# Eight query and key projections as fp32r products, x loaded tile by tile, and unread products of ones

## What was changed

The unread products ahead of the first transposes read a tile of ones that VectorE sets, instead of GpSimd's identity, and there are 10 instead of 8. x comes as three transfers: tile 0, tile 1 on another queue, and the second batch behind tile 0. In the steps 4 to 9, 12 and 13 queries and keys are made as three fp32r products: GpSimd splits three quarters of their weights (`split_projection`, into memory that parts of the experts' second layer take later), VectorE splits the transposed x (`split_xa`). In the loop's steps with `k` = 1 to 4 a piece of values is made ahead of the projections; the second projection for `k` = 1 to 3 goes to the values' bank and waits for their copy. The splits of the experts' weights move in GpSimd's program, and the last piece of values moves from `k` = 3 to 4.

```diff
@@ -129,6 +132,9 @@
         hid_lo = sb("hid_lo", [P, 4, 2, S], F32R)
+        warm = sims[:, 0, 0:P]
         def expert(n):
             return n if n < E else (n - E + PLAIN) % E
...
@@ -170,8 +176,14 @@
         bank_first = [bank_m, bank[3]]
+        QK_PARTS = [0, 2, 3]
+        PARTED = (4, 5, 6, 7, 8, 9, 12, 13)
+        SECOND = (5, 7, 9)
         def proj_bank(s):
-            return bank_x if s == 1 else bank_proj
+            return bank_x if s == 1 else bank_m if s in SECOND else bank_proj
         def unit_bank(u):
             return bank[u % 5] if u < FIVE_BANKS else bank[u % 4]
...
@@ -302,7 +319,7 @@
                     sp.wait_ge(elo_ready, e - NW + 1)
                 sp.dma_start(w1raw[:, e % NW], W1[e]).then_inc(ld_w1[e], 16)
-            sp.dma_start(xr[:, 0:QT], x_t[:, 0:QT]).then_inc(ld_x[0], 16)
+            sp.dma_start(xr[:, 0], x_t[:, 0]).then_inc(ld_first[0], 16)
             for n in range(len(WPIECES)):
                 piece(n)
             first_layer(0)
...
@@ -355,6 +372,15 @@
                 nc.gpsimd.tensor_scalar(wqkv[:, 0, first:first + count], wqkv[:, 0, first:first + count], SCALE, 1.0,
                                         ALU.mult, ALU.mult).then_inc(wq_scaled, 1)
+            def split_projection(n):
+                j = QK_PARTS[n]
+                pool.wait_ge(wq_scaled, 1 if j == 0 else 3)
+                pool.wait_ge(ld_w[2 if j == 0 else 7], 16)
+                w = wqkv[:, 0:2, j * S:(j + 1) * S]
+                nc.gpsimd.tensor_copy(wqk_hi[:, n], w).then_inc(proj_hi_ready, 1)
+                pool.wait_ge(proj_hi_ready, n + 1)
+                nc.gpsimd.tensor_tensor(wqk_lo[:, n], w, wqk_hi[:, n].bitcast(F32), ALU.subtract).then_inc(proj_lo_ready, 1)
             def split_hi(e):
                 pool.wait_ge(ld_w1[e], 16)
                 nc.gpsimd.tensor_copy(w1hi[:, e], w1raw[:, e % NW]).then_inc(ehi_ready, 1)
...
@@ -406,6 +432,9 @@
             def split_second(j):
                 e = PARTS[j]
                 pool.wait_ge(ld_w2[e], 16)
+                if j == 0:
+                    pool.wait_ge(proj_psum, max(PARTED) + 1)
                 if j == 3:
                     pool.wait_ge(proj_psum, STEPS)
                     pool.wait_ge(v_psum, len(VPIECES))
...
@@ -449,8 +478,12 @@
             scale_queries(1)
             nc.gpsimd.iota(iota_k[:, :], [[1, K]], base=0, channel_multiplier=0,
                            allow_small_or_imprecise_dtypes=True).then_inc(iota_ready, 1)
+            split_projection(0)
             scale_queries(2)
+            split_projection(1)
+            FIRST_LAYERS = [(0,), (1, 2), (3, 4), (5, 6), (7,), (), (), ()]
             for k in range(TWOS):
                 u = 4 * k
                 if k == 4:
...
@@ -459,13 +492,14 @@
                 normalise(u + 1)
                 normalise(u + 2)
                 normalise(u + 3)
-                if 2 * k < E:
-                    split_hi(2 * k)
-                    split_lo(2 * k)
-                    split_hi(2 * k + 1)
-                    split_lo(2 * k + 1)
+                if k == 0:
+                    pool.wait_ge(norm_ready, QT * 2)
+                    split_projection(2)
+                for e in FIRST_LAYERS[k]:
+                    split_hi(e)
+                    split_lo(e)
                 if k == 4:
-                    split_second(0)
                     root(2)
                 if k == 5:
                     offset_exponential(0)
...
@@ -475,6 +509,7 @@
                 if k == 6:
                     sigmoid(0)
                     sigmoid(1)
+                    split_second(0)
                 if k == 7:
                     root(3)
...
@@ -510,7 +545,10 @@
         @block.scalar
         def _(act):
-            act.dma_start(xr[:, QT:TT], x_t[:, QT:TT]).then_inc(ld_x[1], 16)
+            act.dma_start(xr[:, 1], x_t[:, 1]).then_inc(ld_first[1], 16)
+            act.wait_ge(ld_first[0], 16)
+            act.dma_start(xr[:, QT:TT], x_t[:, QT:TT]).then_inc(ld_second, 16)
             def copy_first(t):
                 act.wait_ge(xT_first, t + 1)
...
@@ -590,11 +628,11 @@
             for k in range(TWOS):
                 u = 4 * k
                 exponentials(u)
+                if k == 1:
+                    copy_xaT(1)
                 exponentials(u + 1)
                 if k == 0:
                     copy_v(1)
-                if k == 1:
-                    copy_xaT(1)
                 if k == 5:
                     copy_x2nT(0)
                 exponentials(u + 2)
...
@@ -633,7 +671,7 @@
             def keep_busy(count):
                 for _ in range(count):
-                    nc.tensor.matmul(bank_o[:, 0:P], ident[:, :], ident[:, :], start=True, stop=True)
+                    nc.tensor.matmul(bank_o[:, 0:P], warm, warm, start=True, stop=True)
             def values_copied(n):
                 if n < 2:
...
@@ -672,7 +710,7 @@
                 elif n in (5, 6):
                     pe.wait_ge(ctxT_ready, n - 4)
                 elif n == 7:
-                    values_copied(6)
+                    pe.wait_ge(b1_ready, 1)
                 nc.tensor.matmul(v_bank(n)[:, 0:HALF], xaT[:, t * P:(t + 1) * P], wqkv[:, 2, h2 * HALF:(h2 + 1) * HALF],
                                  start=True, stop=True).then_inc(v_psum, 1)
...
@@ -688,8 +726,22 @@
                 else:
                     pe.wait_ge(wq_scaled, 3)
                     pe.wait_ge(ld_w[7], 16)
-                if s >= 2:
+                if s in SECOND:
+                    values_copied((s + 3) // 2)
+                elif s >= 2:
                     pe.wait_ge(qk_ready, s)
+                if s in PARTED:
+                    n, cols, tok = QK_PARTS.index(j // 2), slice(j % 2 * P, (j % 2 + 1) * P), slice(b * S, (b + 1) * S)
+                    pe.wait_ge(proj_lo_ready, n + 1)
+                    pe.wait_ge(xa_split, b + 1)
+                    for a in range(2):
+                        dst = proj_bank(s)[:, a * S:(a + 1) * S]
+                        nc.tensor.matmul(dst, wqk_hi[:, n, a, cols], xThi[:, tok], start=True, stop=False)
+                        nc.tensor.matmul(dst, wqk_hi[:, n, a, cols], xTlo[:, tok], start=False, stop=False)
+                        last = nc.tensor.matmul(dst, wqk_lo[:, n, a, cols], xThi[:, tok], start=False, stop=True)
+                    last.then_inc(proj_psum, 1)
+                    return
                 for a in range(2):
                     last = nc.tensor.matmul(proj_bank(s)[:, a * S:(a + 1) * S], wqkv[:, a, j * P:(j + 1) * P],
                                             xaT[:, b * S:(b + 1) * S], start=True, stop=True)
...
@@ -736,7 +788,7 @@
                 if first == 0:
                     if b == 0:
-                        pe.wait_ge(b1_ready, 1)
+                        values_copied(7)
                         pe.wait_ge(ld_wo, 16)
                     else:
                         pe.wait_ge(x2_ready, b)
...
@@ -751,17 +803,14 @@
             def turn_context(b):
                 pe.wait_ge(ld_ctx, 16)
-                if b == 0:
-                    values_copied(4)
-                else:
-                    values_copied(5)
+                pe.wait_ge(qk_ready, SECOND[b] + 1)
                 for c in range(KT):
                     last = nc.tensor.transpose(bank_m[:, c * P:(c + 1) * P], ctx_sb[:, b * KT + c], ident[:, :])
                 last.then_inc(ctxT_psum, 1)
             def turn_b1():
                 pe.wait_ge(ld_b1, 16)
-                values_copied(7)
+                pe.wait_ge(qk_ready, SECOND[2] + 1)
                 nc.tensor.transpose(bank_m[:, 0:CH], b1r[:, :], ident[0:CH, 0:CH]).then_inc(b1T_psum, 1)
             def similarity(t):
...
@@ -909,8 +958,9 @@
                     if n == NE - 1 or g == QT - 1:
                         last.then_inc(eo_psum, 1)
+            pe.wait_ge(warm_ready, 1)
+            keep_busy(10)
             pe.wait_ge(identity_ready, 1)
-            keep_busy(8)
             turn_first(0)
             keep_busy(1)
             turn_first(1)
...
@@ -921,20 +971,22 @@
                 s, u = 2 * k, 4 * k
                 scores(s)
                 scores(s + 1)
+                if k == 1:
+                    turn_tiles(1, xn)
                 if k == 0:
                     project_v(1)
                     project_v(2)
                 else:
                     attend(s - 2)
                     attend(s - 1)
-                if k == 1:
-                    turn_tiles(1, xn)
                 if k == 5:
                     turn_tiles(2, xn)
+                if 1 <= k <= 4:
+                    project_v(k + 3)
                 if k < 7:
                     project(s + 2)
-                if k < 4:
-                    project_v(k + 3)
+                if k == 0:
+                    project_v(3)
                 if k == 4:
                     project_out(0, 0, PAIRS)
                 if k == 5:
...
@@ -944,8 +996,6 @@
                     aggregate(0)
```

(43 more changed lines are left out.)

## The computation

```python
def attn(inputs, w_qkv, w_o):
    proj = jnp.einsum('bpv,havn->bhapn', inputs, w_qkv)
    q, k, v = proj[:, :, 0], proj[:, :, 1], proj[:, :, 2]
    scores = jnp.einsum('bhqn,bhkn->bhqk', q, k) / jnp.sqrt(64.0)
    out = jnp.einsum('bhqk,bhkn->bhqn', jax.nn.softmax(scores, axis=-1), v)
    b, h, p, n = out.shape
    return jnp.einsum('bpi,ij->bpj', out.transpose(0, 2, 1, 3).reshape(b, p, h * n), w_o)

x = x + attn(layernorm(x), w_qkv, w_o)
x = x + cross_attention(layernorm(x), ctx)
x = x + experts(layernorm(x))
```

## Where the time went without the edit

| | before |
|---|---|
| time, median of 3 (lowest to highest) | 152.4 us (152.08 to 152.61) |
| time of the profiled execution | 152.78 us |
| span of the profiled execution | 150.9 us |
| TensorE products busy, share of the span | 146.6 us, 97% |
| weight loads busy | 124.0 us, 82% |
| VectorE busy | 107.3 us, 71% |
| ScalarE busy | 86.1 us, 57% |
| GpSimd busy | 96.7 us, 64% |
| granted TensorE clock, mean | 1.00 |
| share of TensorE in the chain that ended last | 94% |

### Its profile

The page is one execution under the profiler, slowest core; times in us unless marked ns, Lnnn a source line. Parts: engine busy times, 40 slices in busy tenths (PEclk is TensorE's granted clock), DMA queues, the critical chain, the costliest instruction groups (busy, mean ns, idle before and its releaser), DMA issues.

```text
span 150.9 us, 3235 instructions
## 1 busy us (share of the span) xinstructions
PE 146.6 (97%) x1091; PEld 124.0 (82%) x1091; DVE 107.3 (71%) x271; ACT 86.1 (57%) x247; POOL 96.7 (64%) x153
## 2 busy tenths in 40 slices
PE   5999999999999999999999999999999999999993
PEld 6774867759667897696978979999999999999992
DVE  0659896785975647789698496558588889867823
ACT  3119767575836717798568609569743544456440
POOL 2634988879787780759837671776692665747730
PEclk9999999999999999999999999999999999999999
DMA  5999421189300000000000000300000000501001
GB/s 133 221 257 352 88 104 40 70 220 318 98 0 0 4 0 0 0 0 2 4 0 0 4 0 2 117 28 0 0 0 4 0 0 2 201 14 35 0 4 37
DMA packets 15968, 8.90 MB, mean 59 GB/s; under 512 B 7320, under 2 KB 14544, under 8 KB 15952
## 3 DMA queue, kind: packets, MB, share of 16 engines
q1 hardware_dynamic: 15680, 8.57, 21.1%
q10 hardware_dynamic: 272, 0.13, 0.3%
HBM read 8.42 MB, written 0.28 MB: 58 GB/s over the span
## 4 chain that ended last, share of the span: by engine, by line
PE 94%; DVE 2%; ACT 1%; issue 1%; POOL 0%; POOLq 0%
PE bank L708 10%; PE bank L694 10%; PE bank L717 9%; PE bank L731 9%; PE bank L906 7%; PE bank L676 5%; PE bank L747 5%; PE bank L851 5%; PE bank L852 5%; PE bank L853 5%; PE bank L872 4%; PE bank L874 3%; PE bank L873 3%; PE bank L636 3%; PE bank L809 2%; PE bank L799 2%
## 5 line engine op out<-in xcount | busy, mean ns | idle before, releaser
L381 POOL TENSOR_SCALAR probs<-probs,rden 128x256 f32<-128x256 f32 x64 | 29.7, 482 | 17.9 <-DVE rden L1070 17.8
L533 ACT ACTIVATE probs<-bank,nmax 128x256 f32<-128x256 f32 x64 | 29.4, 482 | 11.8 <-DVE nmax L1065 11.8
L583 ACT ACTIVATE hid<-bank,b1s 128x256 f32<-128x256 f32 x64 | 25.2, 477 | 16.5 <-PE bank L853 16.5
L541 ACT ACTIVATE probsT<-bank 128x512 f32<-128x512 f32 x32 | 16.5, 601 | 12.8 <-PE bank L717 12.8
L1065 DVE TENSOR_REDUCE nmax<-bank 128x2 f32<-128x512 f32 x32 | 20.3, 679 | 2.0 <-PE bank L708 2.0
L424 POOL CAST hid_hi<-hid 128x512 fp32r<-128x512 f32 x20 | 14.4, 727 | 9.4 <-ACT hid L583 8.9
L851 PE MATMUL bank<-xThi,w1hi 128*128 128x256 f32 x64 | 18.6, 291 | 0.0
L1210 DVE TENSOR_TENSOR hid_lo<-hid,hid_hi 128x512 fp32r<-128x512 f32 x20 | 17.0, 874 | 2.3 <-POOL hid_hi L424 2.2
L852 PE MATMUL bank<-xTlo,w1hi 128*128 128x256 f32 x64 | 17.9, 279 | 0.0
L853 PE MATMUL bank<-xThi,w1lo 128*128 128x256 f32 x64 | 17.9, 279 | 0.0
L694 PEld LDWEIGHTS bank<-xaT,wqkv 128*128 128x128 f32 x64 | 11.3, 192 | 7.2 <-issue 5.7
(11 more groups left out here) (128 smaller groups left out, 304.3 us busy)
## 6 DMA issues: line engine op xcount, KB each, us to landing
w1raw<-L_ffn_W SPq DMA_DIRECT2D x8, 256.0 KB, 3.7
w<-L_ffn_W SPq DMA_DIRECT2D x8, 256.0 KB, 5.2
wqkv<-L_attn_w_qkv SPq DMA_DIRECT2D x4, 256.0 KB, 4.7
probsT<-rows SPq DMA_DIRECT2D x2, 512.0 KB, 4.2
wqkv<-L_attn_w_qkv SPq DMA_DIRECT2D x4, 128.0 KB, 3.7
ctx_sb<-ctx SPq DMA_DIRECT2D x1, 512.0 KB, 5.0
wo<-L_attn_w_o SPq DMA_DIRECT2D x1, 512.0 KB, 6.0
probsT<-rows SPq DMA_DIRECT2D x1, 256.0 KB, 5.1
```

The lines of the kernel that those rows point to most:

```text
L381: last = nc.gpsimd.tensor_scalar(probs[:, u % NP, t], probs[:, u % NP, t], rden[:, u, t:t + 1], 1.0, ALU.mult, ALU.mult)
L533: last = nc.scalar.activation(probs[:, u % NP, t], unit_bank(u)[:, t * S:(t + 1) * S], ACT.Exp, bias=nmax[:, u, t:t + 1], accum_out=den[:, ...
L583: last = nc.scalar.activation(hid[:, p % NHID, i], bank_hidden[p % 4][:, i * S:(i + 1) * S], ACT.Gelu, bias=b1s[:, c:c + 1])
```

## Expected

TensorE was taken to bound the attention steps. Parted projections 1.05, second bank 0.25 and start 0.4 summed to 1.7 us gained, so 150.7 us, between 149.5 and 151.9; faster had 0.85, within 0.3% 0.09, slower 0.06.

## On the chip

New time over old: 1.007, so slower.

The changed kernel takes 153.15 us (152.89 to 153.45, 6 runs) beside 152.21 us for the kernel before (151.97 to 152.61, 6 runs): a ratio of 1.007 with an interval of 1.0052 to 1.0088, slower by 0.9 us. The profiled execution took 152.89 us, with a span of 151.1 us and a granted clock of 1.00.

What follows compares the result with a forecast made beforehand.

Steps and rivals of the forecast that it cites:

- the one on the second bank: Second projections of three loop steps: the copy of queries and keys leaves the way, gaining 0.2 to 0.3 us in all.
- The 0.24 us that the prediction read as a wait for the copy: Second projection of a step: 1.10 us in the rows against 0.86 of work; 0.1 was counted as gain in each of three steps.
- The new splits: Splits for the parted projections on GpSimd and VectorE: said to fall into idle time, with no cost in the sum.
- The rival that the prediction named: First four steps: splits and copies of values delay scaling of probabilities, 0.8 us lost in each, 153.9 us; slower had 0.06.
- The start: Ahead of the first LayerNorm: fewer bytes before the first tile and earlier unread products bring all behind about 0.4 us forward.
- The parted products themselves: Projections of queries and keys: 0.71 us instead of 0.86, 0.15 back in each of seven on TensorE's path, 1.05 us.
- The piece of values moved into the fifth step: Loop's fourth and fifth steps: moving values was said to leave TensorE's sum alone.

## Review

### Why the prediction was wrong

A gain of 1.7 us to 150.7 was forecast; the kernel lost 0.9 us.

**The main cause is TensorE standing idle ahead of the second projection of queries and keys in the second to fourth step of the loop: 0.47, 0.70 and 0.39 us, 1.56 in all**, from the last record of the first parted projection (one made as three fp32r products) to the first of the second. The kernel before had about 0.02 in each. Half of it is the order of the waits. TensorE waited for the copy that frees the bank first, and for the split weights and the split x after that. These were set long before (those of the third step at 19.17 and 18.05 us, where the copy ended at 33.17), but its queue comes to them only when the blocking wait is released, so that 0.33 to 0.42 us passed from the end of the copy to the first weight load. With the two waits moved ahead it was 0.11 to 0.12 us, the idle time fell to 0.17, 0.18 and 0.18, 0.53 in all, and the kernel went from a ratio of 1.0070 to 1.0001: 1.05 us, all that it had lost. The shorter gaps make up 0.74 us of this; the other 0.3 is a copy of values that came later in the changed kernel, behind a slower split on VectorE. Two satisfied waits added behind the blocking one in the kernel before opened the same gap, from 0.12 to 0.33 and 0.41 us, and cost 0.21%, or 0.3 us: the direction is confirmed, the full price of 0.7 us that these gaps add up to is not. The Trainium skill, "Advanced Engine Details and Errata", section Network/Comms, gives 50 to 100 ns for reading a semaphore from a sequencer; two waits would by that take an estimated 0.1 to 0.2 us. The trace has 0.21 to 0.31, more than that.

**The step that failed first** is the one on the second bank: it was said to take the copy of queries and keys out of the way and to leave a gain of 0.1 us in each of three steps. With the new bank and order but fp32 products throughout, the stretch from the second step's scores to the fifth's took 27.17 us beside 27.00 before (28.02 less the 1.02 us of the piece of values moved out of it): nothing was gained, though the copy of values, 0.69 us, was hidden beside an fp32 projection of 0.86 us. Beside a parted projection it is not hidden: even with the waits in the better order 0.17 to 0.18 us stay open in each step. The 0.24 us that the prediction read as a wait for the copy (1.10 - 0.86) is what the first product behind a wait counts more, with parted products too (0.36 us instead of 0.12 behind the copy of values), and it stayed, as a blocking wait stood there in every kernel. The new waits for the split weights and the split x had no term in the sum at all. For this stretch the forecast amounts to 27.00 less 0.90 for six parted projections and 0.25 for the bank, 25.85 us; the changed kernel took 27.75. Of the 1.90 us between them, 1.05 went with the order of the waits (26.70 with the bank's wait last), 0.43 are gain of the parted products that did not arrive (27.17 - 26.70 = 0.47 instead of 0.90), and 0.42 the bank and the order (0.17 lost instead of 0.25 won).

**The new splits were said to fall into idle time.** On GpSimd they didn't. It scaled the first probabilities at 13.36 to 13.89 us in the three kernels with both early splits, and at 11.70 to 12.85 in the four without, and in the changed kernel four of TensorE's transposes waited for it. With the bank's wait last and one of the two early splits moved into the second step of the loop, the kernel took 151.69 us, 0.9964 of the kernel before and 0.6 us less than with the bank's wait last alone (0.9946 to 0.9982 beside 0.9986 to 1.0016). On VectorE, the split of the second batch's x took 2.12 us in the changed kernel, where GpSimd cast and subtracted expert weights beside it, and 1.13 in the kernel with the bank's wait last, where most of GpSimd's subtraction came after it. The Trainium skill, "SBUF — State Buffer", section Who interferes with whom, says that a VectorE instruction with two SBUF inputs contends with a GpSimd instruction that reads SBUF. The subtraction, with two such inputs, took 1.45 us beside GpSimd's subtraction, which agrees; beside its cast, which reads SBUF as well, it took 0.71. No run changed this overlap alone, so its share of the loss is argued from the chain. The rival that the prediction named, a delayed scaling of the probabilities, had this side of it, but not its place: it came ahead of the loop's second step and not from the copies of values.

**The start was to bring 0.4 us.** Alone it brought no gain that can be seen: 152.35 us beside 152.43, ratio 0.9996 (0.9975 to 1.0016). x came 0.4 us earlier and the first normalised tile was ready at 4.72 us, but the first transposition has to wait for the unread products ahead of it in TensorE's program, ten of them in two records each, and started at 5.47 us; before, it started at 5.21. A smaller number of them was not tried. The prediction read the wait for x off the row at 3.36 us and didn't ask what else the transposition waits for.

**The parted products themselves** were sized rightly: 0.71 us for six where nothing stands between, against 0.86. In the stretch above they brought 0.47 us; in the total time their gain is not shown: the best kernel with them stands at 0.9964 (0.9946 to 0.9982), the one without them, with the change's start, banks and order, at 0.9983 (0.996 to 1.0006). The piece of values moved into the fifth step cost there about what it gave back a step earlier (1.05 us for 1.02), as forecast.

### What to carry to other kernels

In an engine's queue put the waits that are surely satisfied first and the one that blocks last; two waits behind it took 0.21 to 0.31 us here, when it was released. Before a copy is moved to another place, compare its length with the work that is to hide it: 0.86 us of fp32 products hid a copy of 0.69 us, the faster parted ones did not. Work moved into "idle time" has to be placed against the moment when that engine's next result is needed, not against its busy share.

### What the runs showed of the hardware

- A wait on a semaphore that was set long before is not free on TensorE: behind a blocking wait two of them take 0.21 to 0.31 us, 0.10 to 0.15 each if they cost alike.
- Behind a wait TensorE's first fp32r product of 256 columns counts 0.36 us in the chain, the next ones 0.12.
- VectorE's subtraction on 256 columns, with both inputs in SBUF, took 0.71 us mostly beside GpSimd's cast and 1.45 beside its subtraction; the cast took 0.42 us mostly beside GpSimd's scaling and 0.67 beside its cast.
- Two kernels with the same start differ in it from run to run: the second scores started at 18.13 us in the profile of the kernel before and at 17.31 in the one with two more waits, whose first steps do the same work. The difference is there before the first scores (9.63 and 8.81 us): the first two products of values took 1.85 us in one and 1.12 in the other, at a granted clock of 1.00 in both. A lead of that size in one profile is no gain.
